# A graph attention layer: the product x W by Strassen's scheme on pairs of row tiles, and x added by an accumulating DMA

**Profiler page.** The page is one execution under the profiler, slowest core; times in us unless marked ns, Lnnn a source line. Parts: engine busy times, 40 slices in busy tenths (PEclk is TensorE's granted clock), DMA queues, the critical chain, the costliest instruction groups (busy, mean ns, idle before and its releaser), DMA issues.

```text
span 1888.6 us, 28011 instructions
## 1 busy us (share of the span) xinstructions
PE 1861.6 (99%) x8192; PEld 1540.3 (82%) x8192; DVE 1405.1 (74%) x2729; ACT 1006.8 (53%) x1481; POOL 285.8 (15%) x1033
## 2 busy tenths in 40 slices
PE   8999999999999999999999999999999999999996
PEld 6887888888888888888888888888888888888885
DVE  6677777777777777777777777777777777777776
ACT  4445555555555565555555555555556555555556
POOL 1111111111111111111111111111111111111112
PEclk9999999999999999999999999999999999999998
DMA  8234444345444444444444434443444444444422
GB/s 306 102 135 140 155 150 133 133 140 166 149 134 133 152 155 155 132 136 148 139 155 150 133 133 146 167 144 135 132 155 149 155 146 132 139 139 155 150 95 101
DMA packets 98085, 274.01 MB, mean 145 GB/s; under 512 B 14992, under 2 KB 14992, under 8 KB 97936
## 3 DMA queue, kind: packets, MB, share of 16 engines
q1 hardware_dynamic: 98064, 273.74, 43.8%
HBM read 206.57 MB, written 67.11 MB: 145 GB/s over the span
## 4 chain that ended last, share of the span: by engine, by line
PE 97%; DVE 1%; DMA 1%; ACT 1%; POOL 0%; issue 0%; SPq 0%; POOLq 0%; DVEq 0%
PE Wh_ps L234 24%; PE Wh_ps L236 24%; PE Wh_ps L235 24%; PE hp_ps L252 12%; PE hp_ps L254 12%; DMA z<-in_W 1%; DVE W_low L494 0%; POOL rstd L604 0%; POOL var_eps L602 0%; ACT z L314 0%; DVE xT_low L398 0%; ACT W_high L331 0%; DVE Wh_low L422 0%; DVE Wh_a L429 0%; DVE z L412 0%
## 5 line engine op out<-in xcount | busy, mean ns | idle before, releaser
L234 PE MATMUL Wh_ps<-W_high,xT_high 128*128 128x512 f32 x2048 | 797.8, 390 | 8.9 <-DVE xT_low L398 8.8
L236 PE MATMUL Wh_ps<-W_high,xT_low 128*128 128x512 f32 x2048 | 797.4, 389 | 0.0
L235 PE MATMUL Wh_ps<-W_low,xT_high 128*128 128x512 f32 x2048 | 797.4, 389 | 0.0
L234 PEld LDWEIGHTS Wh_ps<-W_high,xT_high 128*128 128x128 f32 x2048 | 385.0, 188 | 89.1 <-DVE xT_low L398 8.8
L235 PEld LDWEIGHTS Wh_ps<-W_low,xT_high 128*128 128x128 f32 x2048 | 385.1, 188 | 79.9
L236 PEld LDWEIGHTS Wh_ps<-W_high,xT_low 128*128 128x128 f32 x2048 | 384.9, 188 | 79.9
L252 PE MATMUL hp_ps<-Wh_high,adjT 128*128 128x512 f32 x1024 | 399.5, 390 | 1.9 <-DVE Wh_low L422 1.9
L254 PE MATMUL hp_ps<-Wh_low,adjT 128*128 128x512 f32 x1024 | 399.3, 390 | 0.0
L422 DVE TENSOR_TENSOR Wh_low<-Wh_ps,Wh_high 128x512 fp32r<-128x512 f32 x256 | 175.8, 687 | 279.3 <-ACT Wh_high L358 279.2
L486 DVE TENSOR_TENSOR z<-hp_ps,att_scale 128x512 f32<-128x512 f32 x256 | 177.0, 692 | 156.8 <-PE hp_ps L254 149.0
L320 ACT ACTIVATE elu_neg<-z,minus_mean 128x1024 f32<-128x1024 f32 x126 | 144.9, 1150 | 264.0 <-DVE minus_mean L416 264.0
(11 more groups left out here) (60 smaller groups left out, 1196.1 us busy)
## 6 DMA issues: line engine op xcount, KB each, us to landing
xT_tile<-in_xT SPq DMA_DIRECT2D x128, 512.0 KB, 5.1
x_tile<-in_x SPq DMA_DIRECT2D x128, 512.0 KB, 3.3
out<-z SPq DMA_DIRECT2D x128, 512.0 KB, 4.2
adjT_tile<-in_adjT SPq DMA_DIRECT2D x128, 256.0 KB, 3.8
adj_tile<-in_adj SPq DMA_DIRECT2D x128, 256.0 KB, 3.0
z<-in_W SPq DMA_DIRECT2D x8, 512.0 KB, 5.4
elu_neg<-in_a SPq DMA_DIRECT2D x1, 1024.0 KB, 8.3
wide_line<-wide_rows SPq DMA_DIRECT2D x32, 0.5 KB, 2.5
```

The lines of the kernel that those rows point to most:

```text
L234: nc.tensor.matmul(bank[:], high, W_high[:, k, cols], start=(k == 0), stop=False)
L235: nc.tensor.matmul(bank[:], high, W_low[:, k, cols], start=False, stop=False)
L236: return nc.tensor.matmul(bank[:], low, W_high[:, k, cols], start=False, stop=(k == K - 1))
```

**Timings so far.**

- median of 3 runs: 1888.49 us (1888.28 to 1890.89)
- profiled execution: 1890.36 us, span of its trace 1888.6 us
- DVE busy: 1405.1 us (74%)
- ACT busy: 1006.8 us (53%)
- POOL busy: 285.8 us (15%)
- DMA: 274.01 MB, mean 145 GB/s
- granted PE clock, mean: 0.996
- chain of work that ended last: 97% PE

**Task.**

```python
Wh = h @ W                       # 512 x 1024 a batch, 16 heads of F = 64
Wh1 = Wh . a[:F];  Wh2 = Wh . a[F:]          # one number a row and head
e = leaky_relu(Wh1 + Wh2, 0.2)               # the same for a whole row
att = softmax(where(adj == 0, NEG_INF, e)) * adj
out = layernorm(h + elu(att @ Wh))
```

**Patch.** Two row tiles, of two halves of the inner dimension each, and the two column halves of W make a 2 x 2 by 2 x 2 block product. It is now done in 7 block products in place of 8 (the steps s of a pair m, 14 steps a batch), with 4 sums of x blocks for each pair (`sum_x`) and sums of W blocks once at the start. Each step has 4 inner blocks x 3 matmuls into one bank. The row tiles of W_high and W_low are now those of the 7 right-hand operands. The four blocks of the result come out of banks Y, Z and X with three copies on ACT (`keep`) and three additions on DVE (`finish_C`); the fourth stays in PSUM. x_high and x_low are 512 columns wide and have 4 slots; each operand is split where it is used, the high part on ACT and the low part on DVE. The residual x isn't loaded to a tile: POOL issues a DMA that adds x into the tile of exponentials (the -1 of ELU is left out, since the layer norm subtracts the mean). The adjacency tile of a row block exists once, and its count now reads the squares that ACT wrote. The aggregation does its second half of columns first. The loop over batches is unrolled. The scaling of the rows, the softmax steps and the normalisation do the same work as before.

The core of the diff (on DVE, m and s are the pair and the step of i, n is the first tile of the batch before):

```diff
+        W_high = sb("W_high", [P, STEPS, KH, BANK], F32R)
+        W_low = sb("W_low", [P, STEPS, KH, BANK], F32R)
...
+        OPERAND = [xa[0], xq[0], xq[1], xq[0], xa[2], xa[1], xa[3]]
+        OPERAND_SUM = {1: 1, 2: 2, 3: 3, 4: 4}
+        OPERAND_LOAD = {0: 0, 5: 1, 6: 3}
+        BLOCKS = [(0, 1, 3), (1, 1, 4), (0, 0, 5), (1, 0, 6)]
...
+            def product(m, s):
+                g = STEPS * m + s
+                bank = (Y, Z, Y, Z, Y, X, Y)[s][m % 2]
+                slot = g % SLOTS
+                if s == 0 and m >= 2:
+                    pe.wait_ge(head_sum_ready, 3 * (m - 2) + 3)
+                if s in (2, 3, 4):
+                    pe.wait_ge(copied, 3 * m + s - 1)
+                if s == 6:
+                    pe.wait_ge(C_ready, 3 * m + 2)
+                pe.wait_ge(x_low_ready, g + 1)
+                for k in range(KH):
+                    if m == 0:
+                        pe.wait_ge(W_low_ready, 1 + k // 2 if s == 0 else s + 2)
+                    high, low = x_high[:, slot, k, :], x_low[:, slot, k, :]
+                    opens = s in (0, 1, 5)
+                    nc.tensor.matmul(bank[:], high, W_high[:, s, k, :], start=(opens and k == 0), stop=False,
+                                     skip_group_check=not opens)
+                    nc.tensor.matmul(bank[:], high, W_low[:, s, k, :], start=False, stop=False,
+                                     skip_group_check=not opens)
+                    done = nc.tensor.matmul(bank[:], low, W_high[:, s, k, :], start=False, stop=(k == KH - 1),
+                                            skip_group_check=not opens)
+                done.then_inc(step_done, 1)
...
+            def keep(m, i):
+                act.wait_ge(step_done, STEPS * m + i + 1)
+                if m > 0:
+                    act.wait_ge(head_sum_ready, 3 * (m - 1) + (2 if i == 1 else 1))
+                target = (c_even[:, 0:BANK], c_odd[:], c_even[:, BANK:D])[i]
+                nc.scalar.activation(target, (Y, Z, Y)[i][m % 2][:], ACT.Copy).then_inc(copied, 1)
+            def split_Wh(m, e):
+                odd, h, s = BLOCKS[e]
+                b, t = m // 2, 2 * (m % 2) + odd
+                target = Wh_high[:, t, h * BANK:(h + 1) * BANK]
+                if e == 0:
+                    if b > 0:
+                        act.wait_ge(hp_done, 8 * b)
+                        act.wait_ge(sq_ready, T * (b - 1) + (3 if m % 2 else 0))
+                    if b == 0:
+                        act.wait_ge(W_low_ready, 8 if m else 6)
+                if e < 3:
+                    act.wait_ge(C_ready, 3 * m + e + 1)
+                    source = (c_even[:, BANK:D], c_odd[:], c_even[:, 0:BANK])[e]
+                    nc.scalar.activation(target, source, ACT.Copy).then_inc(Wh_high_ready, 1)
+                else:
+                    act.wait_ge(step_done, STEPS * m + s + 1)
+                    nc.scalar.activation(target, Y[m % 2][:], ACT.Copy, scale=-1.0).then_inc(Wh_high_ready, 1)
...
+            def sum_x(m, i):
+                if m >= PAIRS:
+                    return
+                if i == 0:
+                    if m > 0:
+                        dve.wait_ge(x_low_ready, STEPS * (m - 1) + 4)
+                    loaded(m, 2)
+                    loaded(m, 3)
+                    done = nc.vector.tensor_tensor(xq[0][:], xa[2][:], xa[3][:], ALU.add)
+                elif i == 1:
+                    if m > 0:
+                        dve.wait_ge(x_low_ready, STEPS * (m - 1) + 3)
+                    loaded(m, 0)
+                    dve.wait_ge(xq_ready, 4 * m + 1)
+                    done = nc.vector.tensor_tensor(xq[1][:], xq[0][:], xa[0][:], ALU.add)
+                elif i == 2:
+                    loaded(m, 1)
+                    dve.wait_ge(x_low_ready, STEPS * m + 2)
+                    dve.wait_ge(xq_ready, 4 * m + 2)
+                    done = nc.vector.tensor_tensor(xq[0][:], xq[1][:], xa[1][:], ALU.add)
+                else:
+                    dve.wait_ge(xq_ready, 4 * m + 1)
+                    done = nc.vector.tensor_tensor(xa[2][:], xa[2][:], xa[0][:], ALU.add)
+                done.then_inc(xq_ready, 1)
+            def finish_C(m, e):
+                dve.wait_ge(step_done, STEPS * m + 4 + e)
+                if e == 0:
+                    dve.wait_ge(copied, 3 * m + 3)
+                    done = nc.vector.tensor_tensor(c_even[:, BANK:D], Z[m % 2][:], c_even[:, BANK:D], ALU.add)
+                elif e == 1:
+                    done = nc.vector.scalar_tensor_tensor(c_odd[:], Y[m % 2][:], -1.0, c_odd[:],
+                                                          ALU.mult, ALU.subtract)
+                else:
+                    done = nc.vector.tensor_tensor(c_even[:, 0:BANK], X[m % 2][:], c_even[:, 0:BANK], ALU.add)
+                done.then_inc(C_ready, 1)
+            def split_Wh(m, e):
+                odd, h, s = BLOCKS[e]
+                t = 2 * (m % 2) + odd
+                cols = slice(h * BANK, (h + 1) * BANK)
+                high, low = Wh_high[:, t, cols].bitcast(F32), Wh_low[:, t, cols]
+                dve.wait_ge(Wh_high_ready, 4 * m + e + 1)
+                if e < 3:
+                    C = (c_even[:, BANK:D], c_odd[:], c_even[:, 0:BANK])[e]
+                    nc.vector.tensor_tensor(low, C, high, ALU.subtract).then_inc(Wh_low_ready, 1)
+                    dve.wait_ge(Wh_low_ready, 4 * m + e + 1)
+                    nc.vector.tensor_tensor(C, C, a_sum[:, cols], ALU.mult).then_inc(Wh_a_ready, 1)
+                else:
+                    C = Y[m % 2][:]
+                    nc.vector.scalar_tensor_tensor(low, C, -1.0, high, ALU.mult, ALU.subtract)\
+                        .then_inc(Wh_low_ready, 1)
+                    dve.wait_ge(Wh_low_ready, 4 * m + e + 1)
+                    nc.vector.scalar_tensor_tensor(C, C, -1.0, a_sum[:, cols], ALU.mult, ALU.mult)\
+                        .then_inc(Wh_a_ready, 1)
+            def sum_heads(m, i):
+                t = 2 * (m % 2)
+                source = (c_even, c_odd, Y[m % 2])[i]
+                target = (head_sum[:, t, :], head_sum[:, t + 1, HB:H], head_sum[:, t + 1, 0:HB])[i]
+                dve.wait_ge(Wh_a_ready, 4 * m + (3, 2, 4)[i])
+                nc.vector.tensor_reduce(target, source[:].rearrange("p (h f) -> p h f", f=F), AX.X, ALU.add)\
+                    .then_inc(head_sum_ready, 1)
+            def residual_sum(n):
+                t = n % T
+                dve.wait_ge(x_added[t], 16 * (n // T + 1))
...
+            def split_x(g):
+                m, s = g // STEPS, g % STEPS
+                if m >= PAIRS:
+                    return
+                dve.wait_ge(x_high_ready, g + 1)
+                nc.vector.tensor_tensor(x_low[:, g % SLOTS], OPERAND[s][:], x_high[:, g % SLOTS].bitcast(F32),
+                                        ALU.subtract).then_inc(x_low_ready, 1)
...
+            for b in range(B):
+                for i in range(2 * STEPS):
+                    if s in (4, 5, 6):
+                        finish_C(m, s - 4)
+                    if i == STEPS:
+                        split_Wh(m - 1, 3)
+                        sum_heads(m - 1, 2)
+                    if s == 5:
+                        sum_x(m + 1, 0)
+                    if s == 6:
+                        sum_x(m + 1, 1)
+                    if i > 0:
+                        split_x(STEPS * 2 * b + i + 3)
+                    if s in (4, 5, 6):
+                        split_Wh(m, s - 4)
+                    if s == 6:
+                        sum_heads(m, 0)
+                        sum_heads(m, 1)
+                        sum_x(m + 1, 2)
+                    if s == 0:
+                        sum_x(m, 3)
+                    if b > 0 and i in (0, 3, 7, 9):
+                        residual_sum(n + (0, 3, 7, 9).index(i))
+                    for t in adj_at_step(b, i):
+                        count_neighbours(b, t)
+                    if i == 8:
+                        exponents(b, 0)
+                        split_adj(b, 0)
+                        split_adj(b, 1)
+                    if i == 9:
+                        split_adj(b, 2)
+                        sum_flags(b)
+                    if i == 10:
+                        split_adj(b, 3)
+                        scales(b, 0)
+                split_Wh(2 * b + 1, 3)
+                sum_heads(2 * b + 1, 2)
+                split_x(STEPS * 2 * (b + 1) + 3)
...
+            def add_x(n):
+                pool.wait_ge(exp_ready, n + 1)
+                pool.dma_start(elu_place(n), x_rows[n, :, :], accum_op=ALU.add).then_inc(x_added[n % T], 16)
```

More of the change, by code:

```diff
@@ L177, in store @@
[L177 to L187, removed]
@@ L188, in _ @@
-            load_adjT(0, 0)
-            load_adj(0, 0)
[L190 to L196, removed]
-                for t in range(T):
[L198 to L219, removed]
@@ L221, in _, with load_xa, load_W, load_adj @@
-            over_batches(sp, batch)
+            def load_xa(m, i):
```

(181 more changed lines are left out.)

534 lines of the change are left out of this document (271 added, 263 removed).

**Predicted.** The prediction took TensorE to bind before and VectorE to be the busier after: 53.4 us of work, over 3 idle and about 2 for hand-overs, a period of about 59; 32 x 59 = 1888, plus 45, gives 1933; predicted 1930 (1800 to 2010).

**Outcome.** New time over old: 1.299, so slower.

The changed kernel takes 2454.48 us (2452.07 to 2455.68, 4 runs), beside 1888.7 us before: ratio 1.299, 95% interval 1.297 to 1.301. It is 30% slower, although TensorE makes 768 matmuls fewer. The profiled execution has a span of 2450.3 us and a mean granted clock of 0.871.

The account below looks back on a forecast made before the run.

Parts of the forecast that it names:

- a period of about 59 us: Each of the 32 batches: VectorE's work, idle time and hand-overs plus the aggregation's wait, 32 x 59 = 1888 us.
- 232 matmuls of 0.227 us need 52.7 us a batch: TensorE in each batch: 232 matmuls instead of 256, 52.7 us instead of 58.2, alone saving 174 us in all.
- 53.4 us a batch: VectorE's busy time in each batch, 9.9 us more than the 43.5 before, and more than TensorE's.
- The 38.8 us it computed for ScalarE: ScalarE's busy time in each batch, up from 31.1 us: 20 more operations of 0.59 us, less four of 1.04.
- over 3 us: VectorE idle before its first combination, 10.9 us into the batch, with only some 7 us of work queued.
- about 2 us: Hand-overs in each batch, since each block of Wh goes VectorE, ScalarE, VectorE.
- TensorE would wait there for the last low part of Wh: At the aggregation: the last block's low part stands behind VectorE's longest stretch of work; no separate size given.
- The prediction's strongest case for a faster kernel: Leftover aggregation work fills VectorE's idle time in the first four products: period 53.4 us, 1754 us; any faster result 0.27.
- The accumulating DMA: The chain over the DMA at the kernel's end, part of the rise from 27 to about 45 us.
- The 45 us outside the steady part: Start and end of the kernel: 27 us before, about 45 with seven combinations of W and the DMA chain.

**Why the prediction was wrong.**

The prediction was 1930 us (1800 to 2010), from a period of about 59 us for each of the 32 batches; measured were 2454.5 us and a period of 75.2. The direction came out, and in kind for the reason given: VectorE has more work than TensorE, and idle time besides. The idle time was put at about a quarter of what it is.

**The main cause.** With Strassen's scheme the steps of a batch are tied together by operations that alternate between VectorE and ScalarE, each in a fixed order: operand sum, high part of x, high part of Wh, low part of Wh, product with a, next combination. From the first combination of a batch to the first scaling of its rows this chain took 47.8 us, in which TensorE has 10 products of 2.7 us to make. Around it lie the first products, 13.4 us, and the aggregation, 14 us, in which VectorE is idle for 12.1 us and waits for banks, high parts and loads. Together they are 75.2 us, where TensorE needs 52.7. Putting VectorE's operand sums ahead in each step, and one load of x earlier, with no work less on any engine, brought 2454.5 down to 2242.3 us: 6.6 us a batch, about as much as VectorE's waits fell in three places, for a high part of x (2.3 us), for the last high part of Wh (2.4 us) and for the load (2.0 us). With that order, one ScalarE square moved, and the head sums and low parts of x cut to a few columns, it took 1969.0 us.

**TensorE's saving.** The prediction's term that 232 matmuls of 0.227 us need 52.7 us a batch was right only at the full clock. The matmuls were as few as that, but TensorE was busy for 58.2 us: behind the longest gap the granted clock was 0.56 over 4.4 us, and 0.50 over 5 us where the aggregation begins after its wait, the lower of its two levels, 1.2 GHz. So 5.5 us of the lost time are a consequence of the gaps, and the prediction had no term for it. The Trainium skill tells of the same pattern on its page "TensorE: Matmul & The Clock Gate", section "HAM oscillation — how this bites in real kernels": repeated waits (there for DMAs) between blocks of matmuls make each block start at the low clock. The granted clock here agrees: 0.87 with the gaps, and 0.98 in the run of 1969.0 us, in which TensorE is busy for 90% of the span.

**VectorE's work.** The prediction computed 53.4 us a batch from the durations of before; it was 53.1. The 38.8 us it computed for ScalarE came out as 38.0. The amounts were not the error.

**VectorE's idle time, the step that failed.** The prediction gave it "over 3 us" before the first combination and "about 2 us" for hand-overs. Measured were 6.0 us up to the first combination, 9.9 us within the chain and 6.1 us in the aggregation: 22.1 us and not 5 to 6. The prediction counted hand-overs only for the blocks of Wh and had no term for a late answer of ScalarE, which it had at 38.8 of 59 us. It is late in part: VectorE waited 8.7 us a batch for the high parts of x alone, of which 3.6 behind copies that waited for TensorE's products, and 2.3 behind a square that waited for a row sum of VectorE and that also held up the copy that TensorE needed. In the other 2.8 us ScalarE wasn't late: it had been idle and began at once, and VectorE waited for its own sum to come back as a high part. In the aggregation the prediction had next to no idle time, though VectorE waits there for each bank.

**The aggregation's wait.** That TensorE would wait there for the last low part of Wh was right, but its price was not: 4.1 us a batch, where the prediction's terms (53.4 + 3 + 2 us) leave 0.6 of the 59.

**The way to the faster side.** The prediction's strongest case for a faster kernel was that VectorE's idle time is filled, which made 53.4 us a batch and 1754 us. It didn't come, and the period doesn't follow VectorE's work alone: with 6.6 us a batch taken from VectorE in the low parts of x, the time fell by only 1.3 us a batch (2414.2 us); with 4.0 us taken from the head sums it fell by 3.5 (2341.2 us). What a microsecond of VectorE is worth depended on whether ScalarE worked beside it: with the shorter low parts of x VectorE only waited longer for the high parts of Wh (60.8 us in 22 batches, where it had been 7.8 in 21). So a sum of busy times can't give the period.

**The accumulating DMA.** The prediction named it for the end of the kernel only. In the period it costs little: without it the kernel took 2406.0 us, 1.5 us a batch less, though the chain of waits gave it 7% of the span, some 170 us. The 45 us outside the steady part came out near 48 (2454.5 - 32 x 75.2).

**The largest wait wasn't the cause.** TensorE waited 10.3 us a batch for ScalarE's copy. With that copy put ahead of the square this gap was 4.8 us, and the kernel took 2416.4 us, 1.6% less. The page "Perfetto Trace Analysis" of the Trainium skill, section "Identifying the Most-Contended Engine", says to optimize the engine with the highest occupancy first, and to judge TensorE by the busy share of its weight loads (or by its share of the peak FLOPs) instead of its matmuls. By that VectorE (71%) comes ahead of TensorE (weight loads 60%), and the chain of waits agrees with 43% for VectorE. The rule names the engine, and the runs show that its busy share is no measure of what a change is worth: 6.6 us a batch less work in the low parts of x brought 1.3 us, and the same work in another order brought 6.6 and raised the share to 77%.

**What stays open.** The four changes together leave 80 us over the kernel before, though 11.0 us a batch of VectorE's work are left out. Whether a better order alone could bring the full Strassen version below 1888 us wasn't tried, and of the reordering's two parts, the sums and the load, neither was run by itself. The gains of the four aren't additive (12.6 against 15.2 us a batch), so each run's gain is no fixed part of the 566 us.

**What to carry to other kernels.**

Before counting on fewer matmuls, write down the chain of one period across the engines, with each hand-over and the order in which each engine meets it; an engine that is busy for 53 us of a period can need 75 when it waits for an engine that waits for it. Where work alternates between two in-order engines, issue the operation that the other engine needs first, and put independent work behind it: this was worth 212 us here, some 64 of them by a load moved ahead (2.0 us a batch, by VectorE's wait for it). A large wait of the engine that used to be the bottleneck is a place to look, and so is a large share in the chain of waits, but neither is a price: halving TensorE's wait of 10.3 us gave 1.2 us a batch, and taking away a DMA with 7% of the chain gave 2% of the time.

**What the runs showed of the hardware.**

The accumulating DMA of 512 KB took a median of 5.5 to 6.7 us from issue to landing, and 8.4 us in one that ran where a batch begins, against 3.3 us for the plain load of the same x, issued by SyncE, before; its issue alone occupied GpSimd for 0.95 us. After a gap of 10 us the first matmul took 0.80 us, where one takes 0.39 at the full clock, and the granted clock was 0.56 over the 4.4 us from its start. A VectorE operation of 16 columns still took 0.17 us against 0.69 for 512.
